# Transposes of the experts' gathered tokens on float32r views, with a float32r identity

## The edit

The transposes of the gathered tokens go through a new function that gives all three operands as float32r. The identity tile is declared float32r; since the tile is now written in that type, its zeros come from another buffer. All other users of the identity see it as float32, as before.

```diff
+def turned_bits(nc, out, in_, ident):
+
+    return nc.tensor.transpose(out.bitcast(F32R), in_.bitcast(F32R), ident.bitcast(F32R))
...
-        ident = ctx.enter_context(nc.sbuf_tensor("ident", [P, P], F32))
+        ident = ctx.enter_context(nc.sbuf_tensor("ident", [P, P], F32R))
...
-                nc.gpsimd.memset(ident[:, :], 0.0).then_inc(ident_made, 1)
+                nc.gpsimd.memset(halves[:, 0:P], 0.0).then_inc(ident_made, 1)
                 pool.wait_ge(ident_made, 1)
-                nc.gpsimd.affine_select(out=ident[:, :], in_=ident[:, :], compare_op=ALU.not_equal, fill=1.0,
+                nc.gpsimd.affine_select(out=ident[:, :], in_=halves[:, 0:P], compare_op=ALU.not_equal, fill=1.0,
                                         base=0, pattern=[[-1, P]], channel_multiplier=1).then_inc(ident_made, 1)
...
-        attention(nc, x, wT, b_row, b_col, gate, out, n2, aff, ident[:, :], halves[:, :], best_a[:, :], pos_a[:, :],
+        attention(nc, x, wT, b_row, b_col, gate, out, n2, aff, ident[:, :].bitcast(F32), halves[:, :], best_a[:, :], pos_a[:, :],
...
-                ident[:, :], idx[:, :], gates[:, :], xt, V, PT)
+                ident[:, :].bitcast(F32), idx[:, :], gates[:, :], xt, V, PT)
...
                 for c in range(KC):
-                    last = nc.tensor.transpose(xr[:, j % 2, c * P:(c + 1) * P], xg[:, x, j, c * P:(c + 1) * P],
-                                               ident)
+                    last = turned_bits(nc, xr[:, j % 2, c * P:(c + 1) * P], xg[:, x, j, c * P:(c + 1) * P], ident)
                 last.then_inc(xr_filled, 1)
```

## The computation

```python
x = x + conv_attention(_ln_c(x), Wq, bq, Wk, bk, Wv, bv, Wo, bo)   # 8 heads of 64
t = _to_tokens(x)                                                 # (8, 1024, 512)
# experts, with x = _ln_t(t), k = 1024 // 16 * 2 = 128:
affinity = softmax(x @ gate_weight).transpose(0, 2, 1)
gating, index = top_k(affinity, k)
x_in = take_along_axis(x[:, None], index[..., None], axis=2)      # (8, 16, 128, 512)
h = gelu(einsum('bekd,edh->bekh', x_in, w1) + b1)
x_e = einsum('bekh,ehd->bekd', h, w2) + b2
out = zeros_like(x).at[arange(B)[:, None], idx_flat].add(gating * x_e)
t = t + out
```

## The kernel as it stood

| what | value |
|---|---|
| median of 3 executions | 3159.68 us |
| span of the profiled execution | 3146.2 us |
| mean granted TensorE clock | 0.990 |
| TensorE matmul, busy | 3052.1 us (97%) |
| TensorE weight load, busy | 2648.7 us (84%) |
| VectorE, busy | 2279.3 us (72%) |
| ScalarE, busy | 1853.2 us (59%) |
| expert stage, 2550 to 3050 us: TensorE busy in each 100 us | 99.95 to 99.98 us |
| the same stretches: VectorE busy | 57.71 to 60.12 us |

### Profiler output for the unedited kernel

One profiled execution on the slowest core, in us unless ns is written; L12 is line 12 of the kernel. 1 busy time (PEld: TensorE's weight loads), 2 busy tenths in 40 slices (PEclk: granted clock), 3 DMA queues, 4 the chain that ended last, 5 costly groups with the idle time before them and its releaser, 6 DMA issues. The chain is left out here.

```text
span 3146.2 us, 49509 instructions
## 1 busy us (share of the span) xinstructions
PE 3052.1 (97%) x18052; PEld 2648.7 (84%) x18052; DVE 2279.3 (72%) x3547; ACT 1853.2 (59%) x3353; POOL 1115.9 (35%) x1127
## 2 busy tenths in 40 slices
PE   6999999999999999999999999999988999999998
PEld 5988889888889888898888888888877788888886
DVE  6878688678768786886887788878856555555653
ACT  4876678477747766784777487567843333333332
POOL 2225123412512252234125132512455443444443
PEclk9999999999999999999999999999979999999999
DMA  7112221321131232213212312312134566566564
GB/s 241 38 58 101 75 61 46 117 75 38 55 118 62 61 108 69 65 51 115 69 38 66 129 40 65 111 58 65 38 125 94 117 149 142 126 147 143 123 147 60
DMA packets 121619, 283.66 MB, mean 90 GB/s; under 512 B 22464, under 2 KB 30656, under 8 KB 110656
## 3 DMA queue, kind: packets, MB, share of 16 engines
q1 hardware_dynamic: 92736, 213.72, 20.8%
q0 software_dynamic: 28672, 67.13, 11.6%
HBM read 173.08 MB, written 74.15 MB: 79 GB/s over the span
## 5 line engine op out<-in xcount | busy, mean ns | idle before, releaser
L905 DVE TENSOR_TENSOR PT<-ring,PT 128x512 fp32r<-128x512 f32 x1024 | 676.7, 686 | 167.0 <-ACT PT L598 149.2
L598 ACT ACTIVATE PT<-ring 128x512 fp32r<-128x512 f32 x1024 | 582.9, 598 | 177.5 <-PE ring L1032 95.3
L1074 PE MATMUL O<-PT,V 128*128 128x256 f32 x4096 | 673.3, 289 | 0.0
L830 DVE TENSOR_REDUCE nmax<-S 128x1 f32<-128x1024 f32 x512 | 619.2, 1210 | 32.7 <-PE S L1021 32.7
L1032 PE MATMUL ring<-ident,prob 128*128 128x128 f32 x4096 | 614.1, 273 | 19.3 <-DVE PT L905 16.6
L1074 PEld LDWEIGHTS O<-PT,V 128*128 128x128 f32 x4096 | 575.6, 189 | 40.1
L1021 PE MATMUL S<-kd,qs 128*128 128x512 f32 x2048 | 597.8, 413 | 10.3 <-ACT prob L589 8.5
L589 ACT ACTIVATE prob<-S,nmax 128x1024 f32<-128x1024 f32 x512 | 571.5, 1116 | 44.2 <-DVE nmax L830 44.2
L510 POOL COPY oS<-oHL 64x256 f32<-64x256 f32 x256 | 100.7, 393 | 1268.7 <-ACT oHL L655 1263.4
L1032 PEld LDWEIGHTS ring<-ident,prob 128*128 128x128 f32 x4096 | 465.0, 139 | 58.4 <-issue 47.4
L1021 PEld LDWEIGHTS S<-kd,qs 128*128 128x128 f32 x2048 | 346.4, 189 | 60.7 <-ACT prob L589 14.7
(11 more groups left out here) (156 smaller groups left out, 4086.2 us busy)
## 6 DMA issues: line engine op xcount, KB each, us to landing
kd<-kd SPq DMA_DIRECT2D x128, 256.0 KB, 3.7
xt<-w_dram SPq DMA_DIRECT2D x32, 1024.0 KB, 7.9
wqk<-wqk_split SPq DMA_DIRECT2D x24, 1024.0 KB, 4.7
xt<-x_dram SPq DMA_DIRECT2D x16, 1024.0 KB, 7.5
Rs<-rinv_rows SPq DMA_DIRECT2D x56, 256.0 KB, 3.4
PT<-wv_split SPq DMA_DIRECT2D x7, 2048.0 KB, 8.2
oT<-x_dram SPq DMA_DIRECT2D x24, 512.0 KB, 3.5
out_dram<-oT SPq DMA_DIRECT2D x48, 256.0 KB, 8.3
```

Of the source, the lines that this page charges most:

```text
L598: nc.scalar.activation(PT[:, 0, u // 2 % 2, 4 * c:4 * c + 4, u % 2 * P:u % 2 * P + P], ring[:, k % 2, :].rearrange("p (m q) -> p m q", m=4 ...
L830: nc.vector.tensor_reduce(nmax[:, s:s + 1], S[:, s % 2, :], AX.X, ALU.max, negate=True).then_inc(max_done, 1)
L905: nc.vector.tensor_tensor(PT[:, 1, here[0], here[1], here[2]], ring[:, k % 2, :].rearrange("p (m q) -> p m q", m=4), PT[:, 0, here[0], her ...
L1074: last_mm = nc.tensor.matmul(O[:, m % 2, 0:QC], V[:, t, head // 2, 2 * (head % 2):2 * (head % 2) + 2, :].rearrange("p h d -> p (h d)"), PT ...
```

## On the chip

Run time stayed within half a per cent, down by 0.46%.

Five executions of the changed kernel took 3141.90 to 3152.83 us, median 3142.92 us; five of the kernel before, beside them, had a median of 3160.09 us. The ratio is 0.9954, with a 95% interval of 0.9934 to 0.9974: about 15 us faster.

A forecast was written before the change was run, and what follows sets the result against it. TensorE was taken to set the expert stage's time. A 26 us gain, less 6 us for VectorE's subtract and 8 us for the weight load, left 12 us: 3148 us, range 3132 to 3164 us.

The forecast's parts named there:

- The term of 50 ns for each transpose: Expert stage, TensorE: each of 512 transposes shortens by 50 ns in float32r, 26 us in all if the whole shows.
- The line: Float32r matmul durations, 389 ns at 512 columns and 278 ns at 256, carried down to about 222 ns at 128.
- The 8 us for a longer weight load: Expert stage: float32r's weight load, 188 ns against 140 ns, hidden by only 128 columns, eats some 8 us more.
- the strongest way to a slower kernel: Expert stage: float32r's load, 48 ns longer, sets the pace, 156 ns instead of 108; 25 us more, 3184 us; slower 0.14.
- the 58 ns of the line: Expert stage: cost of one float32r transpose in a row, 108 - 50 = 58 ns, carried down from longer matmuls.
- The loss to VectorE: Half of the 32 groups: VectorE's subtract holds the third chunk, the first eight transposes win nothing; 6 us lost.

## Review

### Why the prediction came close, and which of its terms failed

**The main cause.** The 512 transposes of the experts' tokens take less of TensorE's time in float32r, in a stage in which TensorE has hardly a gap. (The stage works in 32 groups, an expert with four images each; a group's tokens are four chunks of 128, turned by four transposes each, and two groups make a pair.) With only the call put back to float32, and the float32r identity kept, the kernel took 3154.65 us against 3155.30 us before; with the whole change it took 3145.05 us beside the same runs. When each transpose was issued twice, the additional one cost 108 ns in float32 and 84 ns in float32r. Why TensorE takes the one type faster, no run shows.

**The direction and the total held.** Forecast were 12 us of gain; the two comparisons show some 15 and 8 us (ratios 0.9954 and 0.9974, whose intervals overlap), and executions at the same granted clock differ by some 9 us. The expert stage explains about 8 of them. Where its rhythm is steady, a pair of groups went from 47.50 to 47.06 us, 5.9 us in all from the row of eight near 2505 us to the last transpose; ahead of that, two stretches in which 16 transposes stand with nothing beside them gave 1.7 us more, at a granted clock of 0.50 to 0.57. In the first two profiles the stage itself is 10.3 us shorter; 1.6 us of that is one projection of 48 matmuls that ran partly at the lower clock before, 12.80 us, and not after, 11.18 us.

**The term of 50 ns for each transpose was mis-sized.** It was carried down from float32r matmuls of 512 and 256 columns (389 and 278 ns) to 128 columns, and would have made a transpose 222 ns long. The median is 248 ns, 24 ns less than in float32. In its place in the stage a transpose was worth less still: with VectorE's wait moved out of the way in both types, a pair of groups differs by 0.59 us, 18 ns for each of its 32 transposes, so 512 of them are worth 9 us, not 26. The line holds at the head of a row alone, where it gives 222 ns and a distance of 58: in the single records of the trace the first transpose lasts 223 ns and the first two distances are 60 and 65 ns, but from the third on a transpose lasts about 249 ns and the distance is 83 to 86.

**The 8 us for a longer weight load had a false premise.** They were an estimate from the 188 ns that the load of an ordinary float32r matmul lasts. The load of a transpose lasts 139 ns in float32r and 140 ns in float32. With that the strongest way to a slower kernel, 156 ns a transpose and 3184 us, falls too. Something does hold a float32r transpose in a row back from the 58 ns of the line, but it isn't a longer load. The overestimated gain and the overestimated costs partly cancelled: that the sum came so near was luck.

The Trainium skill, "TensorE: Matmul & The Clock Gate", section "Back-to-back issue gap", says that in a stream of weight loads and matmuls both set the distance, about 81 ns at 128 columns. The 84 ns of the additional float32r transpose agree with it, the 108 ns of a float32 one do not. In a row of float32r transposes the weight loads also begin 84 to 86 ns apart, from the second on, with no gap between them. That the load, no longer than before, sets the distance there would fit; no run changed the load alone.

**The loss to VectorE was there, but smaller.** The forecast was that in half of the groups the first eight transposes gain nothing, because the third chunk waits until VectorE has subtracted the rounded part of the first: 6 us lost. The wait appeared as said, about 0.16 us of idle TensorE in 14 of the 32 groups. When VectorE did one chunk of weights after its first two subtracts instead of before them, the wait vanished in 13 of them and the pair of groups fell from 47.06 to 46.68 us. With float32 transposes that order gave 47.27 us instead of 47.50. So the order costs 0.38 us a pair with the faster transposes and 0.23 with the slower, and the change lost the difference, 0.15 us a pair, some 2 us over the 14 groups. 0.15 us is eight times 18 ns: the first eight transposes of such a group did gain nothing. This step had its mechanism right, and its size went with the 50 ns.

### What to carry to other kernels

A short matmul isn't priced by a line through long ones, nor by the weight load of another kind of matmul: issue the very instruction twice and read what the stage grows by. That is the price of one more; in its place a transpose can be worth less, here 18 ns where the doubled runs differ by 24. Where an engine sets the pace, making its work shorter moves it nearer to its next wait; look one instruction ahead at what another engine must have finished by then. A gain of a quarter of a per cent is read from a repeated period in the trace, 47.06 against 47.07 us in two runs here, sooner than from totals that differ by 20 us among themselves.

### What the runs showed of the hardware

- The weight load of 128 columns goes by the kind of matmul here, not by the type: medians of 139 to 140 ns for transposes of both types, 188 ns for ordinary float32r matmuls of 256 and 512 columns, 192 ns for ordinary float32 matmuls of 16 columns.
- A transpose's duration less the cost of one more is the same for both types: 272 - 108 = 164 ns and 248 - 84 = 164 ns. The Trainium skill, "TensorE: Matmul & The Clock Gate", section "Part 4: PE-mode transpose", gives about 275 ns for a transpose of this size in bfloat16 in one kernel, the most of it access latency modelled at 173 ns. The 164 ns lie near that; that they are this latency, no run shows.
- The granted clock can fall to 1.2 GHz while TensorE shows no gap. In the attention of the changed kernel's first profile, windows of the trace (stretch and its length in us, busy us and count of PE, PEld, DVE, ACT and POOL, granted clock, DMA share, GB/s) show it:

```profile
328.00:348.00 20.00, 20.00 (x111) 17.22 (x110) 7.56 (x11) 11.02 (x17) 3.87 (x3) 1.00 0.21 53
348.00:352.00 4.00, 4.00 (x28) 4.00 (x28) 0.00 (x0) 1.19 (x2) 0.00 (x0) 0.67 0.00 0
352.00:360.00 8.00, 8.00 (x36) 7.61 (x35) 1.24 (x2) 2.40 (x4) 0.00 (x0) 0.50 0.00 0
360.00:364.00 4.00, 4.00 (x16) 3.27 (x16) 2.48 (x6) 1.18 (x2) 0.00 (x0) 0.62 0.00 0
364.00:372.00 8.00, 6.47 (x39) 4.69 (x38) 6.57 (x8) 6.85 (x15) 0.00 (x0) 1.00 0.05 8
```

Ahead of the fall TensorE did matmuls of 16 columns between transposes:

```profile
345.80 0.96 PE L968 MATMUL O<-gate_sb,Rs 128*128 128x16 f32 x8
346.61 0.63 PE L1165 MATMUL S<-ident,oT 128*128 128x128 f32 x4
347.08 0.96 PE L968 MATMUL O<-gate_sb,Rs 128*128 128x16 f32 x8
...
352.35 1.73 PE L968 MATMUL O<-gate_sb,Rs 128*128 128x16 f32 x8
```

The same eight matmuls take 0.96 us ahead of it and 1.73 us at 1.2 GHz. From the eight transposes at 340.91 us to the first transposes of the affinities at 366.76 us it is 25.85 us; the same stretch of the kernel before, without a fall, is 19.51. With only the call put back, a fall of the same kind stood near 640 us instead. The kernel before went through this work at a granted clock of 1.00, so these matmuls don't always bring a fall; what does, no run shows. Such falls are one reason why the expert stage began between 2350.0 and 2362.0 us in the profiles here.
